# A fourth PSUM slot in the product phase of a linear attention, its denominators divided between two engines, and its output projection issued later

**Profile.** One profiled execution on the slowest core, in us unless ns is written; L12 is line 12 of the kernel. 1 busy time (PEld: TensorE's weight loads), 2 busy tenths in 40 slices (PEclk: granted clock), 3 DMA queues, 4 the chain that ended last, 5 costly groups with the idle time before them and its releaser, 6 DMA issues.

```text
span 1001.7 us, 41271 instructions
## 1 busy us (share of the span) xinstructions
PE 859.6 (86%) x19080; PEld 671.1 (67%) x19080; DVE 582.3 (58%) x989; ACT 409.7 (41%) x950; POOL 357.8 (36%) x474
## 2 busy tenths in 40 slices
PE   1168979999699999876699999989899899999976
PEld 1025545555355555543598989889899798898976
DVE  6556778888388888643157272571734717338171
ACT  2146768787488888843132213022131221311300
POOL 0566656665266766300224013040130311403100
PEclk9979999999799999998799999999999999999999
DMA  7500000000000000001600000000000000000000
GB/s 215 228 25 1 1 2 2 2 1 2 1 2 2 1 2 1 2 1 41 142 5 5 3 15 4 14 5 3 15 4 14 4 4 15 4 9 10 4 9 7
DMA packets 12540, 20.67 MB, mean 21 GB/s; under 512 B 3236, under 2 KB 11216, under 8 KB 11728
## 3 DMA queue, kind: packets, MB, share of 16 engines
q1 hardware_dynamic: 12368, 18.03, 6.2%
HBM read 16.98 MB, written 1.05 MB: 18 GB/s over the span
## 4 chain that ended last, share of the span: by engine, by line
PE 43%; DVE 7%; issue 2%; ACT 0%; POOL 0%; POOLq 0%; DVEq 0%
PE psum L1325 26%; PE psum L1354 12%; PE psum L1340 5%; DVE k_acc L1258 2%; DVE o_s L1285 2%; DVE v_s L1266 1%; DVE k_acc L1255 1%; DVE recip L1277 1%; DVE denom L1274 1%; ACT v_s L1220 0%; POOLq L1085 0%; POOL y_sb L1201 0%; POOL y_sb L1199 0%; ACT y_sb L1234 0%; DVEq L1265 0%
## 5 line engine op out<-in xcount | busy, mean ns | idle before, releaser
L1325 PE MATMUL psum<-xn_t,lin_w 128*64 128x128 f16 x9216 | 282.1, 222 | 18.5 <-DVE k_acc L1258 7.0
L1325 PEld LDWEIGHTS psum<-xn_t,lin_w 128*64 128x64 f16 x9216 | 265.7, 111 | 30.2 <-DVE k_acc L1258 9.4
L1266 DVE TENSOR_TENSOR v_s<-psum,k_sum 128x1024 f32<-128x1024 f32 x64 | 78.1, 1225 | 215.8 <-PE psum L1325 211.6
L1354 PE MATMUL psum<-wo_sb,o_s 64*128 64x128 f32 x2048 | 122.1, 275 | 1.6 <-DVE o_s L1285 1.6
L1168 POOL TENSOR_TENSOR v_s<-v_s 128x1024 f32<-128x1024 f32 x24 | 56.8, 2365 | 186.6 <-ACT v_s L1220 141.4
L1354 PEld LDWEIGHTS psum<-wo_sb,o_s 64*128 64x128 f32 x2048 | 116.6, 188 | 4.3 <-issue 1.7
L1220 ACT ACTIVATE v_s<-psum 128x1024 f32<-128x1024 f32 x32 | 32.8, 1024 | 207.5 <-PE psum L1325 207.5
L556 ACT ACTIVATE prob<-psum,negmax,rn 128x128 f32<-128x128 f32 x256 | 113.2, 464 | 4.3 <-POOL negmax L452 2.9
L1340 PE MATMUL psum<-v_s,q_s 64*64 64x65 f32 x4096 | 86.5, 225 | 25.3 <-DVE v_s L1266 11.9
L1340 PEld LDWEIGHTS psum<-v_s,q_s 64*64 64x64 f32 x4096 | 72.7, 136 | 37.0 <-DVE v_s L1266 12.9
L1227 ACT ACTIVATE q_s<-psum 128x1024 f32<-128x1024 f32 x64 | 65.6, 1025 | 76.5 <-PE psum L1325 76.5
(11 more groups left out here) (141 smaller groups left out, 1248.5 us busy)
## 6 DMA issues: line engine op xcount, KB each, us to landing
wo_sb<-in_L_attn_Wo SPq DMA_DIRECT2D x2, 2048.0 KB, 17.7
lin_w<-in_L_attn_Wq SPq DMA_DIRECT2D x1, 2048.0 KB, 8.1
lin_w<-in_L_attn_Wk SPq DMA_DIRECT2D x1, 2048.0 KB, 12.6
lin_w<-in_L_attn_Wv SPq DMA_DIRECT2D x1, 2048.0 KB, 17.0
wqkv_sb<-in_L_ffn_wqkv SPq DMA_DIRECT2D x2, 768.0 KB, 5.4
x_tok<-in_L_attn_x SPq DMA_DIRECT2D x2, 512.0 KB, 4.8
lin_w<-rotary SPq DMA_DIRECT2D x1, 1024.0 KB, 7.9
x_back<-in_L_attn_x SPq DMA_DIRECT2D x8, 128.0 KB, 2.2
```

What stands on the lines that cost most here:

```text
L1266: nc.vector.tensor_tensor(v_s[:, :, g * GH:(g + 1) * GH], by_head("v", g).rearrange("p n s -> p s n"), k_sum[:, :].unsqueeze(2).broadcast_ ...
L1325: last = nc.tensor.matmul(by_head(kind, g)[h * HALF:(h + 1) * HALF, n, :], weight(WEIGHT[kind], i, a), xn_t[:, b, t, h, :], start=(k == 0) ...
L1354: last = nc.tensor.matmul(psum[:, Y_BANK + u, 0:DIM], o_s[rows, j, :], wo_sb[rows, j, :], start=(j == 0), stop=(j == LD - 1))
```

**Starting point.**

- median of 3 executions: 1006.33 us (999.7 to 1009.48)
- the profiled execution: 1003.49 us, span 1001.7 us
- mean granted TensorE clock: 0.973
- busy, share of the span: PE 859.6 us (86%), PEld 671.1 (67%), DVE 582.3 (58%), ACT 409.7 (41%), POOL 357.8 (36%)
- products, TensorE, line 1340: 4096 matmuls, 86.5 us busy, 25.3 us idle before them
- projections, TensorE, line 1325: 9216 matmuls, 282.1 us busy, 18.5 us idle before them
- output projection, TensorE, line 1354: 2048 matmuls, 122.1 us busy, 1.6 us idle before them
- denominators, VectorE, line 1274: 128 of 219 ns
- late_k and q reads, ScalarE, lines 1220 and 1227: 1024 and 1025 ns each
- output projection's read, ScalarE, line 1234: 8 of 475 ns

**Task.**

```python
def _L0_attn_ref(x, Wq, Wk, Wv, Wo, bo):          # 64 heads of 64, x: 4 x 512 x 128
    q = (x @ Wq).reshape(b, s, h, dh)
    k = (x @ Wk).reshape(b, s, h, dh)
    v = (x @ Wv).reshape(b, s, h, dh)
    q = jax.nn.relu(q) * SCALE
    k = jax.nn.relu(k)
    kv = jnp.einsum('bsid,bsjd->bsdj', k, v)
    out = jnp.einsum('bsid,bsdj->bsij', q, kv)
    q_norm = jnp.einsum('bsid,bsd->bsi', q, k.sum(axis=2))
    out = out / (q_norm[..., None] + EPS)
    out = out.reshape(b, s, h * h)
    return out @ Wo + bo
...
xn = _layernorm(x, axis=-1)
s = _L0_attn_ref(xn, L0_attn_Wq, L0_attn_Wk, L0_attn_Wv, L0_attn_Wo, L0_attn_bo)
g = _silu(_L0_ffn_ref(xn, ...))                   # two layers of windowed attention and a gated MLP
x = x + s * g
return x
```

**Change tried.** PSUM slots now follow a table: in the product phase (the first 24 places of a turn) units go round four slots, the fourth being banks 6 and 7 of the output projection; the q and v units go round three. `denom` has four buffers; units with g % 4 below 2 get their denominator from ScalarE (`take_denominators`), the others from VectorE as before. The four pieces of the output projection come after units q3, q7, v3 and v7, where they came after q1, q5, v1 and v5; `Y_SLOT`, the number of the slot and of the place that first uses it, makes the first `out` unit in banks 6 and 7 wait for ScalarE's read of y.

```diff
--- before.py
+++ after.py
@@ -1073,7 +1073,10 @@
     for n in range(NG):
         UNITS_OF_TURN += [("out", 2 * n), ("out", 2 * n + 1), ("late_k" if n % 2 else "k", n // 2)]
     UNITS_OF_TURN += [("q", g) for g in range(NG)] + [("v", g) for g in range(NG)]
-    SLOTS = 3
+    PRODUCT_PHASE = 3 * NG
+    SLOT_OF = {unit: place % 4 if place < PRODUCT_PHASE else (place - PRODUCT_PHASE) % 3
+               for place, unit in enumerate(UNITS_OF_TURN)}
+    Y_SLOT = 3
     PER = {"k": NP, "late_k": NG - NP, "q": NG, "v": NG, "out": NO}
     WEIGHT = {"q": 0, "k": 1, "late_k": 1, "v": 2}
 
@@ -1097,7 +1100,7 @@
         o_s = sb("o_s", [P, LD, WT])
         k_acc = sb("k_acc", [P, GH, WT])
         k_sum = sb("k_sum", [P, WT])
-        denom = sb("denom", [P, 2, 2, GT])
+        denom = sb("denom", [P, 4, 2, GT])
         recip = sb("recip", [P, 2, 2, GT])
         x_back = sb("x_back", [P, 2, 2, DIM])
         y_sb = sb("y_sb", [P, 2, DIM])
@@ -1112,20 +1115,18 @@
         filled = {kind: sem(f"{kind}_filled") for kind in PER}
         taken = {kind: sem(f"{kind}_taken") for kind in PER}
         late_added, tree_step, ksum_ready = sem("late_added"), sem("tree_step"), sem("ksum_ready")
-        denom_ready, recip_ready = sem("denom_ready"), sem("recip_ready")
+        act_denom_ready, dve_denom_ready = sem("act_denom_ready"), sem("dve_denom_ready")
+        recip_ready = sem("recip_ready")
         y_filled, y_taken, y_chain = sem("y_filled"), sem("y_taken"), sem("y_chain")
         o_ready, stored = sem("o_ready"), sem("stored")
         block = ctx.enter_context(nc.Block())
 
-        def slot_of(kind, g):
-            return UNITS_OF_TURN.index((kind, g)) % SLOTS
-
         def runs_in(kind, t):
 
             return 1 <= t <= TURNS if kind == "out" else 0 <= t < TURNS
 
         def slot(kind, g):
-            first = 2 * slot_of(kind, g)
+            first = 2 * SLOT_OF[kind, g]
             return psum[:, first:first + 2, :].rearrange("p a c -> p (a c)")
 
         def by_head(kind, g):
@@ -1227,6 +1228,13 @@
                 nc.scalar.activation(q_s[:, :, g * GH:(g + 1) * GH], by_head("q", g).rearrange("p n s -> p s n"),
                                      ACT.Relu).then_inc(taken["q"], 1)
 
+            def take_denominators(t, g):
+                act.wait_ge(filled["out"], done("out", t, g))
+                if g > 3 or t > 1:
+                    act.wait_ge(recip_ready, done("out", t, g) - 4)
+                nc.scalar.activation(denom[:, g % 4], by_token(g)[:, :, :, LD], ACT.Identity, bias=keep["lin_eps"][:, 0:1]) \
+                    .then_inc(act_denom_ready, 1)
+
             def take_y(c):
                 act.wait_ge(y_filled, c + 1)
                 if c:
@@ -1236,6 +1244,9 @@
 
             for t in range(TURNS + 1):
                 for n in range(NG):
+                    if n % 2 == 0 and t:
+                        take_denominators(t, 2 * n)
+                        take_denominators(t, 2 * n + 1)
                     if n % 2 and t < TURNS:
                         take_late_k(t, n // 2)
                 if t < TURNS:
@@ -1270,11 +1281,15 @@
             def invert(t, g):
 
                 unit = done("out", t, g)
+                of_its_kind = (t - 1) * NO // 2 + 2 * (g // 4) + g % 2 + 1
                 dve.wait_ge(filled["out"], unit)
-                nc.vector.tensor_scalar(denom[:, g % 2], by_token(g)[:, :, :, LD], keep["lin_eps"][:, 0:1], None, ALU.add) \
-                    .then_inc(denom_ready, 1)
-                dve.wait_ge(denom_ready, unit)
-                nc.vector.reciprocal(recip[:, g % 2], denom[:, g % 2]).then_inc(recip_ready, 1)
+                if g % 4 < 2:
+                    dve.wait_ge(act_denom_ready, of_its_kind)
+                else:
+                    nc.vector.tensor_scalar(denom[:, g % 4], by_token(g)[:, :, :, LD], keep["lin_eps"][:, 0:1], None, ALU.add) \
+                        .then_inc(dve_denom_ready, 1)
+                    dve.wait_ge(dve_denom_ready, of_its_kind)
+                nc.vector.reciprocal(recip[:, g % 2], denom[:, g % 4]).then_inc(recip_ready, 1)
                 dve.wait_ge(recip_ready, unit)
 
             def take_out(t, g):
@@ -1302,10 +1317,12 @@
             def slot_free(kind, g, t):
 
                 place = UNITS_OF_TURN.index((kind, g))
+                if place == Y_SLOT and t > 1:
+                    pe.wait_ge(y_taken, t - 1)
                 for back in range(1, 3 * len(UNITS_OF_TURN)):
                     turn = t + (place - back) // len(UNITS_OF_TURN)
                     before, b = UNITS_OF_TURN[(place - back) % len(UNITS_OF_TURN)]
-                    if runs_in(before, turn) and slot_of(before, b) == slot_of(kind, g):
+                    if runs_in(before, turn) and SLOT_OF[before, b] == SLOT_OF[kind, g]:
                         pe.wait_ge(taken[before], done(before, turn, b))
                         return
 
@@ -1343,11 +1360,11 @@
 
             def project_out(c, piece):
                 if piece == 0:
-                    if c:
-                        pe.wait_ge(y_taken, c)
-                    else:
+                    if c == 0:
                         pe.wait_ge(wo_in, 3 * 16)
                     pe.wait_ge(taken["out"], done("out", c + 1, NO - 1))
+                    if c + 1 < TURNS:
+                        pe.wait_ge(taken["late_k"], done("late_k", c + 1, NG - NP - 1))
                 for j in range(piece * Y_PIECE, (piece + 1) * Y_PIECE):
                     for u in range(2):
                         rows = slice(u * HALF, (u + 1) * HALF)
@@ -1364,7 +1381,7 @@
                         pair_products(2 * n + 1, t)
                     if t < TURNS:
                         project("late_k" if n % 2 else "k", n // 2, t)
-                after = {("q", 1): 0, ("q", 5): 1, ("v", 1): 2, ("v", 5): 3} if t else {}
+                after = {("q", 3): 0, ("q", 7): 1, ("v", 3): 2, ("v", 7): 3} if t else {}
                 if t < TURNS:
                     for kind in ("q", "v"):
                         for g in range(NG):
```

**Predicted.** VectorE and TensorE were taken as nearly tied in the product phase, with TensorE the bound after the change. 10.4 + 14 + 2.1 = 26.5 us off 1003.5 to 1006.3 gave about 978 us, 8 in 10 between 969 and 991.

**Effect.** The kernel now needs 1.5% less time.

The changed kernel takes 993.39 us (median of 20 executions, 983.78 to 1004.62); the kernel before, in 20 executions beside it, 1007.96 us. The ratio is 0.9848, with a 95% interval of 0.9821 to 0.9874: about 15 us faster, where 28 us had been forecast from a median of 1006.33 us. The ratio leaves out executions in a slower state, more than 1.5% above the fastest, so it differs a little from that of the two medians. The profiled execution has a span of 990.7 us, 11.0 us less than before.

The account below looks back on a forecast made before the run.

Parts of the forecast that it names:

- The filled wait: End of q and v phase: an output projection piece fills TensorE's wait for VectorE's last v_s; 7 x 1.49 = 10.4 us off.
- The last turn: Last turn, products without projections, at VectorE's pace: eight denominators leave VectorE, 8 x 0.26 = 2.1 us off.
- The product phases: Seven product phases: VectorE sheds 2.1 us each, fourth slot helps; about 2.0 of TensorE's 3.03 us idle back, 14 us.
- The way to the other side: Product phase: VectorE waits behind ScalarE's late_k read, instruction supply stalls longer, gains lost; near 1009 us (within 1%: 0.05).

**Why the prediction was wrong in size, and right in direction.**

The forecast was 978 us, 28 us faster, and 8 times in 10 between 969 and 991 us; the kernel took 993.39 us, about 15 us faster. Turns 1 to 7 of the linear branch each have a product phase (products of q and v, with projections of k between them) and a q and v phase behind it. The main cause of what was gained is the wait at the end of each turn that the last piece of the output projection now fills: it made the seven q and v phases 12.0 us shorter. The main cause of what was not gained is that in the product phases instructions reach TensorE no faster than they did, whatever work VectorE sheds: these phases took 168.9 us before and 169.9 us after.

- **The filled wait, forecast as 10.4 us: right.** TensorE stood still 1.48 us in each turn for VectorE's last read of v. Moving the four output projection pieces alone, and nothing else, made the kernel 1.3% faster (0.9874, interval 0.9835 to 0.9913), about 12.6 us, and left only one such wait, ahead of turn 1. The q and v phases fell from 272.0 to 259.6 us. ScalarE's read of the output projection's sum, right behind the piece, held up nothing: TensorE shows no wait for it.
- **The last turn, forecast as 2.1 us: right.** Its products, without projections between them, went at VectorE's pace: 19.01 us before, 16.72 us after, and 18.45 us in the changed kernel with all denominators put back on VectorE.
- **The product phases, forecast as 14 us: this step failed.** The forecast took VectorE as TensorE's chief brake there, set the stalls put down to issue (idle time without a wait on another engine) as a fixed rest of 7.5 us, and gave back 2.0 of 3.03 us of idle time in each of seven phases. The 3.03 us came from the longest of the seven: their mean was 24.13 us with 2.16 us idle, 15.1 us in all, and of TensorE's idle time in these turns, the filled wait aside, only 6.1 us was put down to VectorE (its sums of k) and 8.8 us to issue. VectorE did shed the work (20.96 us busy in a phase before, 19.31 us after) and those 6.1 us vanished, but the phases became 1.0 us longer. TensorE's stalls put down to issue rose from 8.8 to 18.1 us and took it all. They are no fixed cost but the shortfall against a rate: they come every 128 matmuls with their weight loads, one 16.4 KB transfer of instructions, each ends 1.2 to 1.6 us after such a transfer has ended, and the transfers start at least 3.26 us apart, while TensorE could use one up in 2.9 us in this phase. The slack that VectorE leaves goes to waiting for instructions. With slots and shared denominators but the pieces at their old places, turns 1 to 7 took 441.04 us, where they had taken 440.91 us.
- **What shows that supply is the cause.** In a further run each pair of k matmuls was issued as one of twice the rows, which mixes up the sums of k but keeps TensorE's time (one of the eight projections of k in a phase took 1.44 us, before 1.46 us, with half the instructions). The changed kernel then took 962.62 us, its product phases fell from 169.9 to 145.9 us, and the stalls from 18.1 to 0.2 us. The kernel before, with the same edit, took 991.47 us, and its product phases 159.0 us. So short supply cost these phases about 10 us before and 24 us after. With it out of the way the change is worth 28.9 us, and 13.1 us of that are the product phases, where the forecast had 14. The reasoning on VectorE held, for a kernel in which instructions arrive in time; how those 13.1 us divide between the fourth slot and the denominators was not tried.
- **The way to the other side** that the forecast named, but gave no term in its sum, was that stalls of instruction supply grow and VectorE waits behind ScalarE. It came true in its first half and ate one term instead of all. The second is mostly a symptom: VectorE waits 41.7 us for ScalarE's denominators in turns 1 to 7, but with all denominators back on VectorE turns 1 to 7 took 426.81 us, not clearly shorter than 429.94 us, the stalls being 12.5 + 2.2 us. That kernel's median gain was 0.8% (0.9889 to 0.9947); how much of its distance to the 1.5% comes from sharing stays open, since its profiled execution differs from the changed kernel's by 8.7 us in the gate half, which neither touches.

The Trainium skill, "Runtime: NRT & Kernel Launch", section "Instruction fetch mechanics", says that an engine's instructions are refilled in blocks of 16 KiB, 256 instructions. The trace agrees: 150 transfers of 16.4 KB for 38,160 TensorE instructions, and stalls 256 instructions apart. The same section says that "The cost of crossing a 16 KiB boundary is one DMA tail-bump, mostly hidden". That holds in the q and v phase, and not in the product phase, where a crossing cost up to 1.0 us of idle time; here the measurement decides.

**What to carry to other kernels.**

Idle time that a profile puts down to issue, in the middle of a run of small matmuls and at equal counts of instructions, was a limit of rate here: compare the engine's own time for such a count with the spacing of the instruction transfers in the same trace before counting on a lighter partner engine. Where supply holds a phase, issue fewer and larger instructions for the same columns. A long piece of independent work placed just ahead of a wait paid whatever the supply: 12.0 us in the q and v phases with all instructions, 11.7 us with fewer. And read a phase from all its turns: the one turn that the forecast took was the longest of seven.

**What was not expected of the hardware.**

- TensorE can outrun its own instructions: transfers of 16.4 KB started no closer than 3.26 us, about 1.0 us long each, while 128 matmuls with their weight loads need 2.9 us where 64-row products (17 ns each, from start to start) meet paired projections (30 ns each). Of 35 product phases with all their instructions, in five kernels, none took less than 23.1 us, which is seven times 3.3 us.
- The variation of the turns goes with this: with fewer instructions turns of the kernel before took 61.39 to 61.41 us each, and with all of them 61.95 to 63.93 us.
- In turn 0 of the changed kernel, without any wait on another engine, TensorE stood still for 6.01 and 4.06 us put down to issue, near the time of the 4 MB load of the output projection's weights, and went on 1.6 us after a transfer of instructions had ended, both times; the stage took 50.29 us, as before (50.89). Whether the load delayed the instructions was not tried.
